# Layer 2's own products issued behind the transposes, and own shares copied first on ScalarE

### What is the reference?

```python
h = (x @ W).reshape(n, H, C)
e = a_src[src] + a_dst[dst]              # edges, then one self loop a node
e = jnp.where(e > 0, e, NEG_SLOPE * e)
m = jax.ops.segment_max(e, dst, num_segments=n)
ex = jnp.exp(e - m[dst])
denom = jax.ops.segment_sum(ex, dst, num_segments=n)
alpha = ex / denom[dst]
msg = h[src] * alpha[..., None]
out = jax.ops.segment_sum(msg, dst, num_segments=n).reshape(n, H * C) + bias
y = out + x
return (y - mu) / jnp.sqrt(var + EPS) * ln_w + ln_b
```

### Which lines change?

For all units but the first of a group, TensorE issues the own product right behind the step's transposes rather than as the step's last work. The first unit's own product stays at the end, behind the transposes of the shares. ScalarE's copy of a group's own shares (`own_first`) is issued before the copies of `att_edge` and `e_row` rather than behind them and the `Ln` and `Exp` beside it. The number of instructions that do work is the same.

```diff
             @blk.tensor
             def _(pe):
+                def own_product(u):
+                    pe.wait_ge(first_copied, u // GU + 1)
+                    if u >= 1:
+                        pe.wait_ge(own_done, u)
+                    for h in range(2):
+                        w = (2 * u + h) % (2 * GU)
+                        last = nc.tensor.matmul(own_ps[:, w * H:(w + 1) * H], hot[:, u % HOT, h, :],
+                                                head_columns(own_first[:, u // GU % 2, :], of_group(u // GU))[:, w, :],
+                                                start=True, stop=True)
+                    last.then_inc(own_summed, 1)
+
...
                         last.then_inc(both_turned, 1)
+                    u = at(15)
+                    if u is not None and u % GU:
+                        own_product(u)
                     u = at(18)
...
                     u = at(15)
-                    if u is not None:
-                        pe.wait_ge(first_copied, u // GU + 1)
...
-                        last.then_inc(own_summed, 1)
+                    if u is not None and u % GU == 0:
+                        own_product(u)
                 run_units(UNITS, 18, body)
...
                         last.then_inc(outer_normed, 1)
+                    g = at(15)
+                    if g is not None and g % GU == 0:
+                        g //= GU
+                        n = of_group(g) * H
+                        act.wait_ge(share_turned, g + 1)
+                        if g >= 2:
+                            act.wait_ge(own_summed, GU * (g - 1))
+                        nc.scalar.activation(own_first[:, g % 2, 0:n], own_ps[:, P:P + n], ACT.Copy, scale=-1.0 / BIG).then_inc(first_copied, 1)
                     u, e, k = at(2), at(2 + LATER), s - 2
                     if u is not None or e is not None:
                         act.wait_ge(e_done, k + 1)
...
                         nc.scalar.activation(score_ps[0:n, 0:2 * P], score_ps[0:n, 0:2 * P], ACT.Exp).then_inc(exped, 1)
-                    g = at(15)
-                    if g is not None and g % GU == 0:
...
```

### What does the profiler show before the change?

One profiled execution on the slowest core, in us unless ns is written; L12 is line 12 of the kernel. 1 busy time (PEld: TensorE's weight loads), 2 busy tenths in 40 slices (PEclk: granted clock), 3 DMA queues, 4 the chain that ended last, 5 costly groups with the idle time before them and its releaser, 6 DMA issues. The chain is left out here.

```text
span 4722.6 us, 90136 instructions
## 1 busy us (share of the span) xinstructions
PE 4413.9 (93%) x21114; PEld 3442.3 (73%) x21114; DVE 3984.7 (84%) x12084; ACT 2635.3 (56%) x6042; POOL 3105.5 (66%) x3736
## 2 busy tenths in 40 slices
PE   6999998769999999999987999999969999999998
PEld 4666664438888888888866777777746666688887
DVE  4677778988999999999974888988867777888887
ACT  2787886544555555555553777777741111255554
POOL 4555552227777777777746888888746666588887
PEclk8999997559999999999997999999989999999999
DMA  5977777983444444444445899999855555788885
GB/s 156 244 219 223 222 219 247 296 251 106 153 152 152 148 149 152 152 152 147 150 155 161 274 275 274 277 274 274 259 158 175 175 175 175 228 260 261 263 261 173
DMA packets 911651, 970.50 MB, mean 206 GB/s; under 512 B 104938, under 2 KB 867672, under 8 KB 911306
## 3 DMA queue, kind: packets, MB, share of 16 engines
q1 hardware_dynamic: 501268, 472.10, 34.2%
q10 hardware_dynamic: 327254, 315.21, 19.6%
q0 software_dynamic: 82784, 179.41, 13.2%
HBM read 654.95 MB, written 363.57 MB: 216 GB/s over the span
## 5 line engine op out<-in xcount | busy, mean ns | idle before, releaser
L601 POOL DMA_INDIRECT layer_xg<-in_x,edge_rows x392 | 387.2, 988 | 332.7 <-PE layer_t_ps L647 240.8
L936 POOL DMA_INDIRECT nodes_near_rows<-x_d,nodes_cur x392 | 418.1, 1067 | 238.1 <-POOL nodes_cur L931 169.8
L1669 POOL DMA_INDIRECT layer_xg<-x_d,edge_rows x392 | 377.6, 963 | 211.3 <-PE layer_x_ps L1742 139.5
L1244 POOL DMA_INDIRECT nodes_near_rows<-hh_d,source_row x392 | 396.0, 1010 | 128.2 <-issue 84.7
L1059 PE MATMUL nodes_h_ps<-w_h,nodes_x2T 128*128 128x272 f32 x1568 | 392.2, 393 | 8.1 <-ACT nodes_x2T L1136 8.1
L1817 ACT ACTIVATE layer_xT<-layer_x_ps 128x512 f32<-128x512 f32 x196 | 117.0, 597 | 495.5 <-PE layer_x_ps L1742 446.2
L680 PE MATMUL layer_agg<-layer_msg,layer_hot 128*128 128x264 f32 x784 | 313.1, 539 | 65.8 <-issue 65.8
L1069 PE MATMUL nodes_hid_ps<-nodes_zT,w_a 128*128 128x256 f32 x1568 | 372.3, 380 | 0.7 <-ACT nodes_zT L1143 0.7
L662 PE MATMUL layer_kv_ps<-w_kv,layer_xT 128*128 128x512 f32 x784 | 371.2, 596 | 0.9 <-DVE layer_made L806 0.9
L1049 PE MATMUL nodes_out_ps<-w_b,nodes_hid 128*128 128x256 f32 x1568 | 371.1, 380 | 0.6 <-ACT nodes_hid L1128 0.5
L1757 PE MATMUL layer_kv_ps<-w_kv,layer_xT 128*128 128x512 f32 x784 | 370.4, 595 | 0.0
(11 more groups left out here) (241 smaller groups left out, 12724.1 us busy)
## 6 DMA issues: line engine op xcount, KB each, us to landing
layer_msg<-msg_d SPq DMA_DIRECT2D x784, 132.0 KB, 3.3
nodes_xin<-x_d SPq DMA_DIRECT2D x392, 256.0 KB
hh_d<-nodes_hh ACTq DMA_DIRECT2D x196, 264.0 KB
x_d<-layer_y ACTq DMA_DIRECT2D x196, 256.0 KB
x_d<-nodes_x2b ACTq DMA_DIRECT2D x196, 256.0 KB
nodes_hin<-hh_d SPq DMA_DIRECT2D x196, 256.0 KB
x_d<-nodes_x ACTq DMA_DIRECT2D x196, 256.0 KB
layer_xin<-x_d SPq DMA_DIRECT2D x196, 256.0 KB
```

The source lines that it names most:

```text
L601: gp.indirect_dma_start(out=xg[:, c % 8, k, :], out_offset=None, in_=x, in_offset=bass.IndirectOffsetOnAxis(ap=edge_rows[:, c, k:k + 1], a ...
L936: gp.indirect_dma_start(out=near_rows[:, r, h, :], out_offset=None, in_=x1_d, in_offset=bass.IndirectOffsetOnAxis(ap=cur[:, r, h:h + 1], a ...
L1244: gp.indirect_dma_start(out=near_rows[:, u % NR, h, :], out_offset=None, in_=hh_d, in_offset=bass.IndirectOffsetOnAxis(ap=source_row[:, 2 ...
L1669: gp.indirect_dma_start(out=xg[:, c % 8, k, :], out_offset=None, in_=x3_d, in_offset=bass.IndirectOffsetOnAxis(ap=edge_rows[:, c, k:k + 1] ...
```

### How long did it take before?

| | |
|---|---|
| time, median of 3 runs | 4683.01 us |
| the profiled execution's own time | 4724.27 us |
| span of its trace | 4722.6 us |
| busy share of the span: PE, PEld, DVE | 93%, 73%, 84% |
| busy share of the span: ACT, POOL | 56%, 66% |
| mean granted clock of TensorE | 0.948 of full speed |
| `nodes2`, first transposes to last `agg` product | 2468.9 to 3474.9 us |
| 2700 to 2800 us: PE, DVE, ACT, POOL busy | 92.8, 91.7, 74.0, 82.5 us of 100 |
| 2700 to 2800 us: DMA share, granted clock | 0.92, 1.00 |

### Did it help?

Change in run time: +0.86%.

The kernel after took 4724.44 us (median of four, 4723.76 to 4724.64), the kernel before 4684.36 us beside it: ratio 1.0086, 95% interval 1.0073 to 1.0098. It is slower by 40 us, forecast was 15 us with a range that ended at 4720.

A forecast was written before the change was run, and what follows sets the result against it. In six of eight steps TensorE's transposes were taken to start when ScalarE had copied e_row. Cost 2.6 less gains 1.8 us, 0.8 a group times 24, gave 19 us, set at 15 us slower: 4698 us, range 4668 to 4720.

The forecast's parts named there:

- the products left a gap in which they had cost nothing: TensorE at step ends: own products fill the wait for ScalarE's e_row copy; moved, six cost 0.44 us each, 2.6 a group.
- Ahead of a group's first own product: TensorE's wait before a group's first own product shrinks from 1.8 to about 0.6 us, gaining 1.2 us a group.
- Late copies of ScalarE: Late e_row copies, with waits of 0.34 instead of 0.2 us and later transposes in a few steps, may return 0.6 us.
- VectorE did run ahead: VectorE gets own sums some 3 us earlier and can run ahead, so its heavy steps no longer delay ScalarE.
- The rival: VectorE's waits on own sums are the true limit; about 1 us a group comes off, 4659 us; chance of faster 0.2.
- Moved behind the transposes, an own product meets no wait: TensorE, after a step's transposes: the own product starts without waiting, so its 0.44 us is paid in full.
- the net: Whole stage, per group: cost of 2.6 us against gains of 1.8 us, of which hardly all will come; 0.8 us slower.
- its own sum of 19 us: Whole stage: 0.8 us a group times 24 is 19 us slower; near 5 if all gains come and more.

### Why was the prediction wrong?

The change put TensorE's own products (multiplications of the edge matrix by the self-loop shares) behind the transposes that open a step, for seven of a group's eight units (a step takes one unit), and let ScalarE copy a group's shares before its other two copies. The prediction said 15 us slower, 4698 us, at most 4720; it was 40 us, 4724.44 us. The direction and most terms held; two were missing. Step lengths below are at full clock; a plain step is one with neither the shares nor the score products.

**The main cause, and it was predicted: the products left a gap in which they had cost nothing.** At a step's end TensorE waits for ScalarE to empty the bank that the next transposes write. In the kernel before, the own product lay in that wait. Behind the transposes it is paid in full: plain steps went from 4.33 to 4.39 us up to 4.78 to 4.83 us, 0.44 us each, 2.67 us over six steps of a group (forecast 2.6). Taking the products out shows it from both sides. In the kernel before most plain steps stayed at 4.38 us without them. In the kernel after the plain steps fell from 4.83 back to 4.39 us, the group from 39.54 to 36.52 us, and the time by 87.5 us. The kernel before lost 49 us too without its products, but in other places: VectorE was told earlier and waited less (26.7 rather than 71.3 us in 650 us), so that the share step fell from 6.22 to 5.20 us, the one late plain step from 4.69 to 4.39 us and the step ahead of the score products by 0.44 us; the rest was clock. TensorE's part of the change alone took 4740.85 us, 58 us above the kernel before.

**The gains were sized right.** Ahead of a group's first own product 1.30 us came back (the share step from 6.22 to 4.92 us; forecast 1.2): TensorE's part alone gives 1.02 us of it, the copy's new place the other 0.28 us. Late copies of ScalarE gave back 0.56 us (two steps of 4.65 and 4.69 us that would be 4.39 us; forecast 0.6). So VectorE did run ahead, as said. The rival, that VectorE was the true limit and the kernel would come out at 4659 us, fell: given its sums some 3 us earlier, VectorE waits for ScalarE's `rstd` instead (59.6 us in 650 us, 94 times).

**The step that failed: "Moved behind the transposes, an own product meets no wait".** For a group's second unit it does. The first unit's product stays at its step's end, the second one's now follows it with only the transposes between, and TensorE must wait until VectorE has read the first sums from `own_ps`. That costs 0.60 us a group, 14 us over the stage, and takes the net from 0.8 to 1.41 us a group (2.67 - 1.30 - 0.56 + 0.60). With that one product issued behind the `agg` products, so that it starts 2.43 us after the step's transposes rather than 1.02 us, the step fell from 5.43 to 4.81 us. The two products write different columns, so the wait may look needless; the Trainium skill, "PSUM — Partial Sum Buffer", section "PSUM bank collisions raise a hardware error", says to guard PSUM by bank and quadrant, not by address. No run here shows what happens without the wait. What the traces show is only its price, 0.60 us.

**The term that was left out: the granted clock.** In some groups TensorE's clock falls to 1.2 GHz for about 3 us in the step behind the shares. In the kernel before that cost seven times 1.40 us, in the kernel after ten times 1.68 us: 7 us more, by one trace of each. The same stretches go far to explain why small edits moved the time by more than their steps. ScalarE's part alone shortened a group by 0.55 us (13 us) and took 25 us off (4658.01 us), as one stretch was left of seven. The later second product saved 15 us in steps and 37 us in all, as the ten went (17 us). In the Trainium skill, "TensorE: Matmul & The Clock Gate", the section "HAM oscillation — how this bites in real kernels" tells how idle gaps in TensorE's work can bring the low clock back time and again; the gaps there are waits for DMA. The traces here agree only in that the low stretches come right after waits of TensorE, at a group's shares, and these are waits of 0.37 to 1.84 us for other engines. The length of the waits doesn't decide. In the kernel with ScalarE's part alone TensorE stood 1.03 us there in most groups, and these had no low stretch; in the kernel after it stood 0.37 us and 0.39 us, and had ten; in the kernel after without most own products it stood 0.37 us and 0.50 us, and had none. The groups come in a regular pattern (in the kernel after three in a row and then three without, up to the last two; in the kernel before every third or fourth). What picks them was not settled.

Added up: 24 groups of 1.41 us are 34 us and the clock gives 7 us, 41 us in all, against 38.6 us between the first and the last transposes of shares in the two traces (the first group and the last two differ from the rest), and 40 us in the timed runs. Of the 25 us that the prediction was short, the wait for VectorE is 14 us and the clock 7 us. The other 4 us are what it had taken off its own sum of 19 us, for further gains that did not come.

So the change joined a gain and a loss. ScalarE's reorder is worth 25 us by itself; TensorE's move costs some 66 us on top of it (4658.01 to 4724.44 us).

### What carries over to other kernels?

Work that sits in a wait costs nothing, and busy shares don't show it; before moving it, ask what ended the wait behind it, and whether that wait shrinks by what moves away. When one unit of a group keeps its old place and the next is issued earlier, the two come close together: look for the reader of the first that must be done before the second may write. Test the halves of a change apart, as here one half was worth keeping.

### What did the runs show of the hardware?

TensorE's granted clock fell to half for about 3 us at a time in a stage in which TensorE was busy about 90% of the time (602.13 of 650 us in the kernel before, 583.47 us in the kernel after). Apart from the start of the stage, it fell in 7 of 24 groups in the kernel before, in 10 in the kernel after and in 17 with TensorE's part alone, always in the step behind the shares. From the third group on it fell in one group with ScalarE's part alone and in none of the three others. The kernel with ScalarE's part alone differs from the kernel before by the place of one small copy, and the one with the second unit's product later (none) from the kernel after (10) by the place of one product. Leaving out most own products, which makes TensorE less busy (571.32 and 573.62 of 650 us), left none from the third group on either. Such stretches were worth 7 to 17 us between two kernels, as much as the edits themselves.
